# Two masked-attention layers on one core: the low part of the probabilities made in two Pool operations with a count for each

### What is the reference?

```python
# layer 0, for all 4096 rows
scores = (masked_x @ Wlq) @ (x @ Wlk).T * scale
scores = where(adj, scores, -1e9)          # plus one global and one self term
p = exp(scores - row_max)
x1 = layernorm(x + maximum(p @ (x @ Wlv + blv) / denom + ..., masked_x))
# layer 1
scores = where(adj.T, (x1 @ Wq.T) @ (x1 @ Wk.T).T, -1e30)
out = layernorm(x1 + softmax(scores) @ (x1 @ Wv.T))
```

### Which lines change?

Pool subtracts one chunk of keys (512 columns) at a time and counts each on `p_lo`. TensorE waits for the chunk's own count before its products; in the second layer the wait ahead of a pair stays beside it, for the first chunk.

```diff
             def probs_low(g):
                 pool.wait_ge(p_hi, g + 1)
-                nc.gpsimd.tensor_tensor(probs_lo[:, SLOT[g]], pair_slot(g), f32(probs_hi[:, g % RING]), ALU.subtract
-                                        ).then_inc(p_lo, 1)
+                for par in range(2):
+                    part = slice(par * QB, (par + 1) * QB)
+                    nc.gpsimd.tensor_tensor(probs_lo[:, SLOT[g], part], pair_slot(g)[:, part], f32(probs_hi[:, g % RING, part]),
+                                            ALU.subtract).then_inc(p_lo, 1)
...
             def values_product(g):
                 pe.wait_ge(in_v[g % RING], 16 * (g // RING + 1))
-                pe.wait_ge(p_lo, g + 1)
                 if g == 0:
                     pe.wait_ge(mean_set, 5)
                 for par in range(2):
+                    pe.wait_ge(p_lo, 2 * g + par + 1)
                     for j in range(QT):
...
                 for par in range(2):     # in turned_products
+                    pe.wait_ge(p_lo, 2 * g + par + 1)
                     hi = probs_hi[:, ring, par * QB:(par + 1) * QB]
...
                     pe.wait_ge(in_v[g % RING], 16 * (g // RING + 1))     # in turned_waits
-                pe.wait_ge(p_lo, g + 1)
+                pe.wait_ge(p_lo, 2 * g + 1)
```

### Where does the old version spend its time?

One profiled execution on the slowest core, in us unless ns is written; L12 is line 12 of the kernel. 1 busy time (PEld: TensorE's weight loads), 2 busy tenths in 40 slices (PEclk: granted clock), 3 DMA queues, 4 the chain that ended last, 5 costly groups with the idle time before them and its releaser, 6 DMA issues.

```text
span 1632.5 us, 23061 instructions
## 1 busy us (share of the span) xinstructions
PE 1613.0 (99%) x8884; PEld 1387.8 (85%) x8884; DVE 1250.0 (77%) x1680; ACT 898.5 (55%) x1001; POOL 695.2 (43%) x332
## 2 busy tenths in 40 slices
PE   8999999999999999999999999999999999999997
PEld 6889999899999989998889887788888888888876
DVE  6777787787877878788798978867676776867873
ACT  4336454655556555556655565455556555555554
POOL 5004344444444434344444534334444443444466
PEclk9999999999999999999999999999999999999999
DMA  9445445554536455465434565343434334343344
GB/s 260 137 153 152 136 115 139 162 143 122 176 111 169 136 162 148 131 187 155 150 124 158 179 205 165 99 136 111 131 107 132 120 117 128 105 138 114 123 142 155
DMA packets 186028, 233.90 MB, mean 143 GB/s; under 512 B 75328, under 2 KB 145856, under 8 KB 185920
## 3 DMA queue, kind: packets, MB, share of 16 engines
q1 hardware_dynamic: 185920, 232.43, 47.0%
HBM read 182.03 MB, written 33.59 MB: 132 GB/s over the span
## 4 chain that ended last, share of the span: by engine, by line
PE 92%; DVE 6%; issue 1%; ACT 1%; DMA 0%; SPq 0%; POOLq 0%; POOL 0%; ACTq 0%; DVEq 0%
PE ps_s L811 47%; PE ps_acc L983 21%; PE ps_acc L959 7%; PE ps_acc L961 7%; PE ps_acc L960 7%; PE ps_s L836 1%; DVE slots L1366 1%; DVE run L1382 1%; DVE slots L1418 1%; PE ps_s L942 0%; DMA xslab<-in_x_dram 0%; PE ps_s L948 0%; DVE keys_lo L1311 0%; DVE ebuf L1445 0%; DVE accs L1504 0%
## 5 line engine op out<-in xcount | busy, mean ns | idle before, releaser
L736 POOL TENSOR_TENSOR probs_lo<-slots,probs_hi 128x1024 fp32r<-128x1024 f32 x256 | 644.8, 2521 | 908.3 <-ACT probs_hi L1117 908.1
L811 PE MATMUL ps_s<-q_split,keys_hi 128*128 128x512 f32 x2048 | 645.2, 396 | 5.1 <-DVE accs L1504 1.4
L1195 ACT ACTIVATE slots<-slots 128x1024 f32<-128x1024 f32 x256 | 271.3, 1060 | 562.9 <-DVE slots L1418 562.8
L1366 DVE TENSOR_TENSOR slots<-ps_s,mask 128x512 f32<-128x512 f32 x512 | 345.8, 687 | 203.4 <-PE ps_s L811 200.3
L811 PEld LDWEIGHTS ps_s<-q_split,keys_hi 128*128 128x128 f32 x2048 | 371.9, 188 | 86.4 <-DVE q_split L1311 7.3
L811 PE MATMUL ps_s<-q_split,keys_lo 128*128 128x512 f32 x1024 | 403.7, 394 | 0.0
L983 PE MATMUL ps_acc<-probs_hi,vring 128*128 128x512 f32 x1024 | 321.7, 395 | 0.5 <-issue 0.5
L1418 DVE TENSOR_TENSOR slots<-slots,ps_s 128x1024 f32<-128x1024 f32 x256 | 308.9, 1210 | 8.2 <-PE ps_s L948 8.1
L1382 DVE TENSOR_TENSOR run<-run,slots 128x1024 f32<-128x1024 f32 x220 | 309.0, 1404 | 0.9
L959 PE MATMUL ps_acc<-vring,probs_hi 128*128 128x258 f32 x1024 | 291.2, 284 | 0.0
L961 PE MATMUL ps_acc<-vring,probs_lo 128*128 128x258 f32 x1024 | 290.0, 283 | 0.0
(11 more groups left out here) (156 smaller groups left out, 883.8 us busy)
## 6 DMA issues: line engine op xcount, KB each, us to landing
vring<-v_kept SPq DMA_DIRECT2D x128, 514.0 KB, 3.5
vring<-rows_kept SPq DMA_DIRECT2D x112, 512.0 KB, 3.3
adj<-in_adj_dram SPq DMA_DIRECT2D x64, 256.0 KB, 3.8
v_kept<-vring SPq DMA_DIRECT2D x16, 514.0 KB, 3.6
rows_max<-in_L_gnn_masked_x_dram SPq DMA_DIRECT2D x16, 512.0 KB, 4.6
rows_kept<-vring SPq DMA_DIRECT2D x16, 512.0 KB, 4.0
xslab<-in_x_dram SPq DMA_DIRECT2D x8, 512.0 KB, 9.1
e_kept<-ebuf SPq DMA_DIRECT2D x8, 512.0 KB, 3.7
```

Source lines behind the costliest of these rows:

```text
L736: nc.gpsimd.tensor_tensor(probs_lo[:, SLOT[g]], pair_slot(g), f32(probs_hi[:, g % RING]), ALU.subtract).then_inc(p_lo, 1)
L811: last = nc.tensor.matmul(dst, lhs(i, h), rhs(j, h), start=n == 0, stop=n == len(terms) - 1)
L1195: nc.scalar.activation(pair_slot(g), pair_slot(g), ACT.Exp).then_inc(exped, 1)
L1366: nc.vector.tensor_tensor(slots[:, SLOT[g], par * QB:(par + 1) * QB], bank(n), mask[:, place % 2, par], ALU.add).then_inc(bank_done, 1)
```

### How long did it take before?

| | before |
|---|---|
| median of 3 runs | 1633.9 us (1633.13 to 1636.44) |
| profiled execution: own time, span | 1634.27 us, 1632.5 us |
| granted TensorE clock, mean | 0.999 |
| TensorE products, busy | 1613.0 us (99%) |
| VectorE, busy | 1250.0 us (77%) |
| ScalarE, busy | 898.5 us (55%) |
| Pool, busy | 695.2 us (43%) |
| of it the low parts (L736), 256 operations | 644.8 us, 2521 ns each |

### What was expected?

TensorE was taken to bound the kernel, busy for 1613.0 of 1632.5 us. The sum was 1633.9 + 0.6 for added waits + 0.1 for a stall at the end = 1634.6 us, range 1632.0 to 1639.0.

### Faster or slower?

Run time stayed within half a per cent, down by 0.22%.

The changed kernel takes 1630.76 us (median of 14 runs, 1629.62 to 1632.0), against 1634.14 us (14 runs, 1632.59 to 1636.44) for the kernel before: 3.4 us less, a ratio of 0.9978 with a 95% interval of 0.9971 to 0.9985. The profiled execution took 1629.84 us, its span is 1628.1 us.

What follows compares the result with a forecast made beforehand.

Steps and rivals of the forecast that it cites:

- Waits that are already met: On TensorE between products: each costs 0 to 5 ns; 128 more in the first layer, some 256 in the second, taken as 0.6 us.
- The end: Last four subtractions, where Pool works without a pause: half takes about 1.31 us, a pair 2.62 to 2.75, ending at 1617.4 to 1617.9.
- a stall of 0 to 0.2 us: At the kernel's end, once: TensorE wants the last half at 1617.68 us; the sum takes 0.1 us for it.
- The step that failed: Steady part: low part is finished well before its product begins, so giving half earlier brings nothing; no wait to shorten.
- a hidden wait on the low part: Condition for a gain, on TensorE; the list of waits was said to show none; faster by over 0.2% given 0.06.

### Why was the prediction wrong?

The forecast was 1634.6 us with a range of 1632.0 to 1639.0 and a chance of 0.06 for a gain of over 0.2%; measured were 1630.76 us, a gain of 0.22%.

**What was right.** Waits that are already met cost TensorE nothing: in the first layer the step from the first chunk's last product to the second's first, with the added wait between, is 118.84 ns in the mean over 128 pairs, and was 118.85 without; in the second layer it is 232.8 ns in both. So the 0.6 us that the sum set aside for these waits were not there. The end did not suffer from Pool either: the forecast took 2.62 to 2.75 us for a pair in two operations and a stall of 0 to 0.2 us. The trace shows 2.53 us a pair and no wait on Pool; two steps there are 0.1 us longer each, behind a load, so the little that was lost there was not the stall of the forecast.

**The step that failed** is the first one: that the change can reach TensorE only through the low part, so that with no wait on the low part in the list "giving half of it earlier brings nothing". It looked for Pool among the releasers. But Pool also acts on VectorE, with no semaphore between them. In the kernel before, 58 VectorE operations took over 0.15 us longer than the shortest of their kind, 88.3 us in all. Every one of the 58 began while a Pool operation was under way, and ended at most 1.1 us after one did, never more than the shortest of its kind takes by itself. After the change it is 80 operations, but 47.3 us. VectorE operations that read one operand from PSUM and one from SBUF were never stretched: the 512 additions of the mask lie between 649 and 694 ns and the 256 subtractions of the maximum between 1187 and 1222 ns, while the running maximum, with two inputs in SBUF, goes from 1209 up to 3499 ns.

The Trainium skill has a rule for this in the page "SBUF — State Buffer", section "Who interferes with whom": a VectorE instruction with two SBUF inputs contends with a Pool instruction that reads SBUF, for a shared pair of ports that is an exclusive lock, and the order of issue decides which of the two blocks. The trace agrees: a VectorE operation that needs 0.49 us alone, issued 0.12 us after Pool's subtraction, ran 2.55 us, to 0.28 us past Pool's end. The other way round, 39 of the 256 whole subtractions took over 2.6 us, up to 3.49 where the shortest took 2.38; each began while a VectorE operation on SBUF data was under way. Two SBUF inputs are not needed for a hold: a copy with one took 2.52 us, and 0.43 in its fastest case.

**The main cause of the gain** is therefore the length of one Pool operation, which fell from 2.43 to 1.30 us in the median. VectorE was held for half as long, and in a few places TensorE had been waiting for that VectorE work: while the rows of the second layer's first block were finished (1.38 us of idle time, 0.14 after) and ahead of the row maximum of the last block (0.54, then none). Between TensorE's 170th and 8701st product, a stretch that leaves out the first loads and the end, the changed kernel needs 3.64 us less than before (1543.08 against 1546.72). With two operations but one wait for the whole pair, 2.72 of these 3.64 us stayed, and the kernel took 1631.88 us against 1633.39. With four pairs of 256 in two operations, chosen for these places, 1.92 of the 3.64 us were there; with all but those four, 0.82 us, and the waits were back. About 1.2 us of the 3.64 are not at these places but in small steps late in the first layer: they stay with the whole-pair wait (1.12) and with all but the four pairs split (0.96), and not with the four alone (0.12). In whole-kernel times the last two versions are not told apart from the kernel before (ratios 0.9993 and 0.9997, intervals that hold 1), and the whole-pair wait keeps 1.5 us of gain, where the change has 3.4. The start and the end vary by a microsecond or two between executions; so the attribution rests on the middle of the traces, one execution of each version.

**The smaller cause** is what the diff does at face value, and the prediction ruled it out as well: "a gain would need a hidden wait on the low part". There was one. Ahead of the first product of the last block TensorE idled for 0.48 us, which the list put down to "issue"; Pool's operation ended about 0.1 us before TensorE went on. With the whole-pair wait alone put back, 0.6 us of idle time came back there and the same stretch grew by 0.92 us.

The rows to see it were in the trace before: the second longest wait of TensorE was one of 1.4 us on VectorE, and an 8-element VectorE operation showed 2.38 us.

### What carries over to other kernels?

When an engine changes the length of its operations, ask not only who waits on its semaphores but who shares a port with it: a VectorE operation that takes far longer than the shortest of its kind, and ends with a Pool operation, is held by Pool, though the list of waits names only VectorE. Look first at the bottleneck engine's few waits on VectorE, since most of the time saved on VectorE (37 us of 40 in the version with all pairs but four split) brought TensorE only 0.8 us. Shorter Pool operations hold VectorE for less, but each has a cost of its own: four for a pair made the stretch above faster by another 1.2 us and lost 2.3 us behind it, where Pool's subtractions set the pace.

### What did the runs show that was not expected?

The held operation's own duration contains the hold: an 8-element subtraction took 2.39 us beside Pool operations of 2.43, 1.27 beside those of 1.30 and at most 0.71 beside those of 0.74, and 0.16 alone. And the last two loads of the kernel took 3.3 to 6.1 us to land in different executions, and where they took longest TensorE waited 1.6 us for them.
